# Layer 1 of a graph network: messages scattered into four accumulator tables instead of seven, and summed from two buffers

## What was changed

`SUMS` goes from 7 to 4: four tables are cleared in layer 0, the columns of the scatter stage go round four tables (a scatter waits for the one four places before it), and the node stage loads and adds four. There, two buffers `part0` and `part1` with semaphores of their own replace one buffer, and the loop over groups is written out for SyncE and VectorE. The scatter stage's code is otherwise as it was.

```diff
-SUMS = 7
+SUMS = 4
...
         if post == 1:
-            part = ph.sb("part", [P, SUMS, GT, D])
-            y2 = ph.sb("y2", N3)
+            part = [ph.sb(f"part{q}", [P, SUMS, GT, D]) for q in range(2)]
...
+        if post == 1:
+            part_in = [ph.sem(f"part_in{q}") for q in range(2)]
+            part_used = [ph.sem(f"part_used{q}", credit=1) for q in range(2)]
...
                 if post == 1:
-                    sp.wait_ge(rows_used, g + 1)
+                    q = g % 2
+                    sp.wait_ge(part_used[q], g // 2 + 1)
                     for t in range(SUMS):
-                        sp.dma_start(part[:, t, :, :], k.by_src[t][0:P * NT, :].rearrange("(p t) c -> p t c", t=NT)[:, bass.ds(g * GT, GT), :]).then_inc(rows_in, 16)
+                        sp.dma_start(part[q][:, t, :, :], k.by_src[t][0:P * NT, :].rearrange("(p t) c -> p t c", t=NT)[:, g * GT:(g + 1) * GT, :]).then_inc(part_in[q], 16)
...
-            two_ahead(sp, NG, load, store)
+            if post == 1:
+                load(0)
+                load(1)
+                load(2)
+                store(0)
+                for g in range(1, NG - 2):
+                    load(g + 2)
+                    store(g)
+                for g in range(NG - 2, NG):
+                    store(g)
+            else:
+                two_ahead(sp, NG, load, store)
...
-                if post == 1:
-                    v.wait_ge(rows_in, g * (16 * SUMS) + 16 * SUMS)
-                elif post is not None:
+                if post not in (None, 1):
                     v.wait_ge(rows_in, g * (16 * GT) + 16 * GT)
...
                 elif post == 1:
-                    ch.link(v.tensor_tensor(part[:, 0:3, :, :], part[:, 0:3, :, :], part[:, 3:6, :, :], ALU.add))
-                    ch.step(v.tensor_tensor(y[:, :, :], part[:, 0, :, :], part[:, 1, :, :], ALU.add))
-                    v.tensor_tensor(y2[:, :, :], part[:, 2, :, :], part[:, 6, :, :], ALU.add).then_inc(rows_used, 1)
-                    v.wait_ge(rows_used, g + 2)
-                    ch.link(v.tensor_tensor(y[:, :, :], y[:, :, :], y2[:, :, :], ALU.add))
+                    q = g % 2
+                    v.wait_ge(part_in[q], (g // 2 + 1) * (16 * SUMS))
+                    ch.link(v.tensor_tensor(part[q][:, 0:2, :, :], part[q][:, 0:2, :, :], part[q][:, 2:4, :, :], ALU.add))
+                    v.tensor_tensor(y[:, :, :], part[q][:, 0, :, :], part[q][:, 1, :, :], ALU.add).then_inc(part_used[q], 1)
+                    v.wait_ge(part_used[q], g // 2 + 2)
                     v.scalar_tensor_tensor(out=xg, in0=y[:, :, :], scalar=0.0, in1=xg, op0=ALU.max, op1=ALU.add).then_inc(x_done, 1)
...
-            with v.Fori(1, NG) as g:
-                ch.loop(g - 1, turn)
-                finish(g)
-                norm(g)
-                table(g - 1)
-            ch.end(NG - 1)
+            if post == 1:
+                for g in range(1, NG):
+                    finish(g)
+                    norm(g)
+                    table(g - 1)
+            else:
+                with v.Fori(1, NG) as g:
+                    ch.loop(g - 1, turn)
+                    finish(g)
+                    norm(g)
+                    table(g - 1)
+                ch.end(NG - 1)
```

More of the change, by code:

```diff
@@ L765, in table @@
                                                 op=ALU.add, axis=AX.X))
-            turn = {None: 0, 0: 6, 1: 3, 2: 0, 3: 9}[post] + {0: 13, 1: 4, 2: 5, 3: 4, None: 0}[pre]
+            turn = {None: 0, 0: 6, 1: 1, 2: 0, 3: 9}[post] + {0: 13, 1: 4, 2: 5, 3: 4, None: 0}[pre]
             finish(0)
             norm(0)
-            with v.Fori(1, NG) as g:
-                ch.loop(g - 1, turn)
-                finish(g)
-                norm(g)
-                table(g - 1)
-            ch.end(NG - 1)
+            if post == 1:
[10 more added lines that the diff above has]
+                ch.end(NG - 1)
             table(NG - 1)
```

## The program it belongs to

```python
def _L1_gnn_ref(x, edge_index, edge_attr, W_lin, b_lin, W_edge, b_edge):
    h = x @ W_lin + b_lin
    row, col = (edge_index[0], edge_index[1])
    x_j = h[col]
    msg = x_j + (edge_attr @ W_edge + b_edge)
    aggr = jax.ops.segment_sum(msg, row, num_segments=h.shape[0])
    return jax.nn.relu(aggr)
...
edge_index = jnp.stack([src, dst])
h = jnp.maximum(_layernorm(x, axis=-1), 0.0)
x = x + _L1_gnn_ref(h, src, dst, edge_attr_64, L1_gnn_W_lin, L1_gnn_b_lin, L1_gnn_W_edge, L1_gnn_b_edge)
```

## Where the time went without the edit

| | |
|---|---|
| time, median of 3 runs | 11363.92 us (11343.08 to 11364.77) |
| span of the profiled execution | 11371.2 us |
| busy: GpSimd / VectorE / TensorE / ScalarE | 71% / 54% / 48% / 20% |
| layer 0 edge stage | 710.7 us (first clearing DMA) to about 2790 us |
| layer 1 scatter stage, first to last scatter issued | 3294.6 to 6274.5 us |
| layer 1 node stage, from its first table load | 6284.3 us to about 6530 us |
| clearing DMAs | 98, of 480 KB each |
| table loads of the node stage | 98, of 448 KB each, 5.9 us median from issue to landing |

### Profiler output for the unedited kernel

How to read it: one execution, slowest core, us unless ns; L and a number is a source line. 1 busy time by engine, 2 the same in 40 slices (tenths; PEclk the granted TensorE clock), 3 DMA queues, 4 the chain that set the end, 5 groups by cost and what they waited for, 6 DMA issues and landing times. The chain is left out here.

```text
span 11371.2 us, 101250 instructions
## 1 busy us (share of the span) xinstructions
PE 5469.1 (48%) x25095; PEld 4417.6 (39%) x25095; DVE 6116.0 (54%) x14809; ACT 2311.7 (20%) x3979; POOL 8105.1 (71%) x7075
## 2 busy tenths in 40 slices
PE   3025555555256555555552277777674333333320
PEld 2025555555245444444442244444343333333320
DVE  7837777777565445445442745455443344444446
ACT  2001111111133233233231133333332100000002
POOL 0577777777568888888888077777774577777774
PEclk7557777777555555555555555566656555555555
DMA  6735554555245555555554534344331233333332
GB/s 256 287 128 175 173 177 167 170 175 177 79 106 97 92 84 86 93 84 85 94 84 45 185 113 130 119 125 124 122 117 50 68 105 111 105 111 105 111 104 66
DMA packets 599284, 1388.89 MB, mean 122 GB/s; under 512 B 172180, under 2 KB 427414, under 8 KB 548358
## 3 DMA queue, kind: packets, MB, share of 16 engines
q0 software_dynamic: 401696, 474.45, 22.7%
q1 hardware_dynamic: 189198, 805.66, 20.3%
q10 hardware_dynamic: 8064, 105.98, 2.3%
HBM read 750.29 MB, written 635.28 MB: 122 GB/s over the span
## 5 line engine op out<-in xcount | busy, mean ns | idle before, releaser
L1027 POOL DMA_INDIRECT e_row<-tab,e_sidx x3136 | 3142.9, 1002 | 1233.9 <-issue 955.1
L1340 POOL DMA_INDIRECT by_src<-e_sums,e_to x1568 | 2498.7, 1594 | 531.7 <-issue 415.2
L1027 POOL DMA_INDIRECT e_row<-tab0s,e_sidx x1568 | 1674.9, 1068 | 479.1 <-issue 477.7
L1126 DVE SCALAR_TENSOR_TENSOR e_row<-e_row,e_kb 128x132 f32<-128x132 f32 (+1 forms) x4536 | 1617.7, 357 | 162.3
L1187 PE MATMUL e_eT<-ident,e_row 128*128 128x128 f32 x3136 | 712.0, 313 | 1394.0 <-DMA e_row<-tab0s,e_sidx 1394.0
L1213 PE MATMUL e_scp<-wet,e_eft 16*128 16x4 f32 x3136 | 677.5, 350 | 1448.0 <-DMA e_eft<-in_edge_attr_T 1448.0
L1471 PE MATMUL e_sps<-e_f,e_same 128*128 128x128 f32 x3136 | 764.9, 426 | 1141.7 <-issue 1094.0
L1213 PEld LDWEIGHTS e_scp<-wet,e_eft 16*128 16x128 f32 x3136 | 672.8, 328 | 1452.8 <-issue 748.1
L1471 PEld LDWEIGHTS e_sps<-e_f,e_same 128*128 128x128 f32 x3136 | 702.1, 329 | 1183.6 <-issue 1120.6
L880 DVE SCALAR_TENSOR_TENSOR e_f<-e_f,e_kb 128x132 f32<-128x132 f32 x3024 | 1079.2, 357 | 108.7
L1187 PEld LDWEIGHTS e_eT<-ident,e_row 128*128 128x128 f32 x3136 | 552.0, 221 | 1397.9 <-issue 1397.9
(11 more groups left out here) (279 smaller groups left out, 8007.2 us busy)
## 6 DMA issues: line engine op xcount, KB each, us to landing
rows<-e_row SPq DMA_DIRECT2D x112, 1904.0 KB
e_f<-spread SPq DMA_DIRECT2D x112, 1848.0 KB, 7.6
spread<-zero_rows ACTq DMA_DIRECT2D x56, 1848.0 KB
rows<-e_row SPq DMA_DIRECT2D x56, 1792.0 KB
e_attr<-in_edge_attr_T SPq DMA_DIRECT2D x56, 896.0 KB, 11.2
e_row<-tab,e_sidx POOLq DMA_INDIRECT x3136
by_src<-e_zero SPq DMA_DIRECT2D x98, 480.0 KB
n_part<-by_src SPq DMA_DIRECT2D x98, 448.0 KB, 5.9
```

Source lines behind the costliest of these rows:

```text
L1027: pool.indirect_dma_start(R[q][:, j, 0:GC], None, table, bass.IndirectOffsetOnAxis(ap=sidx[q][:, j:j + 1], axis=0)).then_inc(rows_in[q], 16)
L1126: ch.link(v.scalar_tensor_tensor(out=rq[:, j, 0:SUM], in0=prev, scalar=kb[q][:, j:j + 1], in1=rq[:, j, 0:SUM], op0=ALU.mult, op1=ALU.add))
L1340: pool.indirect_dma_start(k.by_src[j % SUMS], bass.IndirectOffsetOnAxis(ap=to[q][:, j:j + 1], axis=0), sums[q][:, j, :], None, compute_op= ...
```

## Measured

The edit cost 2.0% of the run time.

The kernel after takes 11593.42 us, median of 4 runs (11584.36 to 11602.37), against 11364.35 us (11343.08 to 11370.38, 4 runs): a ratio of 1.0203, 95% interval 1.0188 to 1.0217. It is 229 us slower.

The account below looks back on a forecast made before the run. GpSimd was taken to pace layer 1's scatter stage and VectorE the node stage behind it. Terms +195 - 44 - 3 - 5, about +140 us, made 11505 us, given as 11500 us, range 11305 to 11640.

Parts of the forecast that it names:

- the new limit of 7.4 us: Scatter stage of layer 1: with four tables GpSimd waits for a scatter issued 7.4 us earlier, stopping up to 5.7 us per chunk.
- the old one of 13.1 us: Scatter stage with seven tables: the awaited scatter was issued some 13.1 us earlier; 207 gaps sum to 67.0 us, hardly felt.
- one scatter that waited 0.41 us: Scatter at 4611.75, 12.4 us after a chunk's loads: taken as sign that landing beside loads can take about 13 us.
- The mean landing of 11 us, 3.6 us lost per chunk, 195 us: Scatter stage: most chunks show no real wait, so mean slowest landing 11 us; 3.6 us lost in 54 chunks, about +195 us.
- The 5.7 us per chunk: Scatter stage: upper limit of GpSimd's stop per chunk, 13.1 - 7.4 us, if a scatter takes 13.1 us to land.
- The node stage, 44 us and 3 us for the first load: Node stage, paced by VectorE: shorter and fewer sums save 3.1 us a group, -44 us; shorter first load 3 us more.
- The second buffer: Node stage: the second buffer hides loads that are already hidden; no gain counted.
- Less to clear in layer 0, 5 us, at most 10: Layer 0: clearing four tables instead of seven moves less data beside GpSimd, which sets the pace; -10 us at most, -5 summed.
- The sum: Whole kernel: +195 - 44 - 3 - 5, about +140 us, giving 11505 us.

## Review

### Why the prediction was right in its direction and low in its size

**Main cause.** With four tables a scatter may be issued only when the one four places before it, issued 7.4 us earlier, has landed; beside the two large loads of each chunk a scatter takes some 12.4 us to land, and GpSimd goes on 0.78 us after that. GpSimd, which sets the pace of the scatter stage, therefore stands still for 5 to 7 us in nearly every chunk (52 such stops), 291 us in all, and the stage goes from 2980 to 3269 us. With seven tables kept and only the wait set four places back, the kernel took 11640.73 us against 11353.49, and its stage 3268.2 us. With four tables and no chunk loads the stage took 2980.3 us, with not one stop. With four tables and the same loads moved apart in time, the time was 11328.45 us, a little below the 11353.49 of the kernel before (ratio 0.9980, 0.9971 to 0.9990).

**That the new limit of 7.4 us would bite, and the old one of 13.1 us hardly did: right.** It was read from one scatter that waited 0.41 us instead of the usual 0.30, 12.4 us behind the loads. In the kernel before 17 gaps were longer than usual, by 5.1 us in all, every one of them 12.2 to 13.6 us behind the loads; after, 54 stops stand at the same distance.

**The mean landing of 11 us, 3.6 us lost per chunk, 195 us: the step that missed.** The loss was 289 us, 5.4 us per chunk. The argument was that most chunks show no real wait, so their slowest landing must be well below the limit. A wait that is not seen tells only that the landing is under the limit, not by how much. In the kernel before, the median of each chunk's slowest landing was 12.4 us, the latest 13.3, and the scatter that waits for one starts 0.78 us after it: 13.2 us from issue to issue. Around the loads, where some descriptor writes take 1.6 to 2 us, seven places are 13.5 us, so the margin was 0.3 us; four places are 7.9 us there, and 13.2 - 7.9 is the 5.3 to 5.4 us lost. The 5.7 us per chunk that the prediction had worked out first, from issue to issue, and then cut down, was the better number: 54 times 5.7 is 308 us.

**The node stage, 44 us and 3 us for the first load: right.** From the first table load to the first gather of layer 2 it took 201.4 us instead of 252.1, 51 us less; a group went from 16.4 to 13.0 us, and the first sum began 7.3 us after the first load instead of 10.4. With this part of the change alone (seven tables scattered, four summed) the kernel took 11312.62 us against 11353.49, 41 us less. The second buffer was said to hide what was hidden already, and that holds: before, the sum waited for its loads 205.3 us, of which 203.7 stood before the first group.

**Less to clear in layer 0, 5 us, at most 10: no such gain.** The gathers of that stage, which follow each other on GpSimd with some 0.3 us between them, took as long as before. The first scatter of layer 1 came at 3303.7 us instead of 3294.6, and in the other runs at 3297 to 3302 us, with seven tables cleared as with four. The gathers of that stage, the first row of before, the second of after:

```profile
L1027 POOL DMA_INDIRECT e_row<-tab0s,e_sidx x1568 | 1674.9, 1068 | 479.1 <-issue 477.7
```

```profile
L1045 POOL DMA_INDIRECT e_row<-tab0s,e_sidx x1568 | 1679.1, 1071 | 479.0 <-issue 477.6
```

**The sum** was 11505 us, given as 11500 us, with a range to 11640; 11593 us came. With 289 in the place of 195 and nothing for the clearing it would have been 11364 + 289 - 51 = 11602 us.

**What holds a scatter back beside a load.** From one to four microseconds after the first load is issued hardly a scatter row starts: 2.5, 0.8 and 0.5 in a microsecond, as the mean over the chunks of the kernel after, against 80 before the load. Later about one 512-byte row starts for each piece of a load: 26 rows and 27 pieces of 14,784 bytes, which take 0.56 us each, in the sixth microsecond, and 15 and 15, then 14 and 14 of 14,336 bytes, which take 1.09 us, in the eighth and ninth (in the seventh and the tenth there are more rows than pieces, 40 to 25 and 17 to 13). In the chunk shown above these rows start singly, nearly each within 0.02 us of the end of a piece. The Trainium skill, "DMA: Bandwidth & Descriptors", section "Queues, rings and completion order", states that each DMA engine serves its queues in turn, a whole packet at a time, a packet typically being about 9 to 17 descriptors. The trace agrees that there are turns in those later microseconds, but a turn counted here is one row or one piece, not 9 to 17. In the first three the load went nearly alone, and no run shows why. Cutting the pieces to about 3.6 KB took the stops from 291 us to 130, not to nothing. Not settled either is why, with short pieces, few rows start for two microseconds between one scatter and the next (7 and 15 rows in a microsecond, with 84 before and 77 after): it was seen, and no run isolates it. Neither bears on the main cause.

### What to carry to other kernels

A limit on how many DMAs may be in flight costs nothing until the slowest of them takes longer than the limit allows, and then it costs the whole difference each time: before lowering such a depth, take the slowest landing, beside the largest load that can run with it, and not the mean, and add the time from the landing to the next issue (0.78 us here). That a wait shows only 0.1 us somewhere is a sign that the margin is gone, not that it is wide. Where a shallow depth is wanted for what it saves elsewhere (here 41 to 51 us in the summing), move the large loads apart in time before taking slots away: with four tables and the loads apart the kernel was 25 us faster than before. Cutting them short alone was not enough, 11426.58 us against 11360.83.

### What the runs showed of the hardware that was not expected

- A scatter of 128 rows of 512 bytes lands in 3.3 us alone and in 12.4 us (median) when 2.7 MB of loads are issued 0.4 to 2.3 us after its own issue begins: the load that comes later goes ahead of the scatter that was issued first.
- A load of 0.9 MB to 64 partitions (the attributes) delays a scatter by 4.1 us, as much as 1.8 MB to 128 partitions (the rows) delay it with 4.8; its pieces of 14,336 bytes take 1.09 us, those of 14,784 bytes 0.56 us.
- An accumulating scatter lands in the same time into one of four tables as into one of seven, at every distance from the load.
- The scatter that waits for a landing starts 0.78 us after the last of the 16 semaphore updates of that landing.
